# Counting only the lower digit before the first pass of a radix sort, and closing blocks without GpSimd's queue drain

## The chip, the cores and the metric

The kernel runs on one core of one Trainium2 chip. A NeuronCore has five engines: TensorE (PE, matrix products into PSUM), VectorE (DVE), ScalarE (ACT), GpSimd (POOL) and SyncE (SP, which here only issues transfers). They run side by side and wait for one another on semaphores. Transfers are issued by SP, ACT or POOL and are carried out by 16 DMA engines. The metric is the device time of one execution, in microseconds (us).

## The reference

Five graph layers over 50,000 nodes with 256 features and 25,000 edges, each followed by a layer norm. Every layer sums messages over the edges that end in the same node (for the fourth layer: start in it):

```python
N, D, E = 50000, 256, 25000
agg = segment_sum(msgs[src], dst, N) / max(counts, 1)      # layer 0, mean
x = layernorm(x + relu(agg @ W_l.T + b_l + x @ W_r.T) + x)
...
```

The layers that follow are two relational convolutions (one stage), a mean convolution, a GCN convolution and an attention layer with a softmax over the edges of a node.

`dst` and `src` are lists of 25,000 node numbers below 65,536. The kernel needs the edges once in the order of `dst` and once in the order of `src`, and for every node the place of its last edge.

## The kernel before

**Stages.** The program is a row of blocks (`nc.Block`). Inside a block each engine has its own instruction stream; at its end all engines meet in a barrier, and only then does any engine start the next block. The blocks are: weights; a priming block with a few small transfers; sort pass `lo`; sort pass `hi`; `prepare` for each of the two orders (`pd`, `ps`); the relation table; then e0, n0, e1, n1, e2, n2, e3, n3, e4, n4, e5, n5. An edge pass (`e`) gathers 200 x 128 rows by indirect transfers of POOL and writes running sums to DRAM (`seg_d`, `seg_s`); its last act on POOL is to gather one row per partition (`headrow`), correct it, scatter it back, and wait for it to land. A node pass (`n`) fetches batches of 768 nodes and their sums, multiplies, normalises and stores. e5 is the attention pass, written out in `attention_pass`.

**The sort.** It is a radix sort with two digits of 8 bits, of two lists at once (`LISTS = 2`: by `dst`, by `src`). The 25,600 padded edges of a list lie on 128 partitions x `T = 200` columns. A step handles one column of one list: a slot `k = j * TURNS + t`, 8 slots in a ring (`SLOTS`), `ROUNDS = 50` rounds of 8, so 400 slots in all.

In block `lo` the kernel before first runs a **counting loop** (L490 to L495 on DVE, L568 to L574 on PE). Per slot DVE writes two one-hot matrices of 128 x 256, `hot_upper` for the upper digit and `hot_lo` for the lower (helper `one_hot`, L486), and PE multiplies them in two halves into the table `pn`, a 256 x 256 count of both digits per list. Then comes a **middle**: DVE copies the table, scans it, PE sums it in several ways (L581 to L587), DVE makes `base_lo` and `base_hi` (where each value of the lower and of the upper digit begins) and `end_row` (where each node's edges end). SP writes `end_row` to DRAM and reads it back in the layout of the node passes (L444, L450).

Then comes the **pass** proper. For a pair of slots DVE makes `hot_lo`, PE adds `lowerb` times it onto `ph_lo`, DVE multiplies and sums out the rank (L534), ACT turns it into an integer (L549) and copies the record (L547), POOL scatters 128 records to `sorted_lo` (L611), and PE adds `restb` times the one-hot (L601) to close the column. Each slot's buffers come free through semaphores of the slot 8 places earlier: `hot_used` (PE to DVE), `to_ready` (ACT to DVE), `scattered` (landing to ACT). POOL waits at the end of the block until its last scatters have landed. Block `hi` does the same pass with the upper digit, from `sorted_lo` loaded by four transfers into `stage` and turned by PE (L562); it has no counting loop.

Every block is opened by `nc.Block()`. In that form POOL runs a drain of its descriptor queue before it joins the barrier at the block's end.

## Time and profile before

| | |
|---|---|
| median of 3 runs | 6907.13 us (6906.45 to 6920.78) |
| the profiled execution | 6917.4 us, its span 6915.7 us, so 1.7 us lie around the span |
| busy share of the span | PE 64%, PE weight load 45%, DVE 64%, ACT 38%, POOL 68% |
| mean granted TensorE clock | 0.788 of full speed |
| HBM traffic | 200 GB/s over the span |

Times in the views are us from the start of the span, unless marked ns. `<-` after a figure names what ended the idle time before an instruction. Row names drop buffer numbers. In a view by windows PEclk is the granted clock, 0.50 being 1.2 GHz and 1.00 being 2.4 GHz. Drains, semaphore and branch instructions have no rows of their own: a drain is seen as a stretch in which nothing runs.

### The profile page before, as it was taken

How to read it: one execution, taken by the hardware profiler on the slowest of the kernel's cores; microseconds unless marked ns; L12 is line 12 of the kernel's file. 1: busy time of each engine (PE TensorE's matmuls, PEld its weight loads, DVE VectorE, ACT ScalarE, POOL GpSimd, SP SyncE). 2: the span in 40 equal slices, each digit the busy share in tenths (PEclk: the TensorE clock that was granted, in tenths of full speed). 3: DMA queues.
4: the chain of work that ended last, by engine and by line, in shares of the span. 5: the costliest groups of instructions: out<-in, count | busy, mean ns of one | idle time of the engine just before them, and what ended most of it. 6: DMA issues, size and time to landing. Idle time of an engine off the chain costs nothing. (4 is left out here: it accounts for less than half of the span.)

```text
span 6915.7 us, 99690 instructions
## 1 busy us (share of the span) xinstructions
PE 4409.3 (64%) x20439; PEld 3137.6 (45%) x20439; DVE 4441.0 (64%) x12135; ACT 2635.3 (38%) x6623; POOL 4700.4 (68%) x4787
## 2 busy tenths in 40 slices
PE   5755455279798898988989989400006891004988
PEld 1211111057687676776767767300005771003666
DVE  6755455577687885557867766455434666665776
ACT  0133222155465322333225555344442333333555
POOL 0377677447677786777877757677676776776664
PEclk9755555579899999999999999755558996557999
DMA  1000000037799456996559986688777995556998
GB/s 19 6 2 2 6 2 2 8 106 204 250 309 309 143 144 210 305 305 201 144 184 394 394 320 204 212 304 303 242 211 245 310 312 156 156 151 241 362 352 290
DMA packets 559141, 1385.87 MB, mean 200 GB/s; under 512 B 162837, under 2 KB 321234, under 8 KB 559042
## 3 DMA queue, kind: packets, MB, share of 16 engines
q0 software_dynamic: 206240, 498.61, 25.2%
q1 hardware_dynamic: 296066, 578.31, 24.9%
q10 hardware_dynamic: 56736, 308.03, 10.9%
q14 instruction: 85, 0.70, 0.0%
q8 instruction: 14, 0.23, 0.0%
HBM read 913.84 MB, written 470.69 MB: 200 GB/s over the span
## 5 line engine op out<-in xcount | busy, mean ns | idle before, releaser
L1090 POOL DMA_INDIRECT in_n<-seg_d,ends_d x1955 | 1902.8, 973 | 722.9 <-issue 584.7
L1134 ACT COPY xT_n<-ps_n 128x512 f32<-128x512 f32 x975 | 509.1, 595 | 1487.9 <-PE ps_n L1107 1487.9
L1120 PE MATMUL ps_n<-w_g,xT_n 128*128 128x256 f32 x3128 | 766.0, 396 | 50.2 <-DVE u_n L1210 49.4
L1147 ACT ACTIVATE u_n<-u_n,scale_n 128x256 f32<-128x256 f32 x1564 | 796.6, 596 | 1.9 <-ACT u_n L1147 1.9
L1120 PE MATMUL ps_n<-w_root,xT_n 128*128 128x256 f32 x3128 | 763.3, 395 | 47.3 <-DVE u_n L1229 46.7
L1120 PEld LDWEIGHTS ps_n<-w_g,xT_n 128*128 128x128 f32 x3128 | 587.1, 194 | 180.3 <-issue 93.1
L1120 PEld LDWEIGHTS ps_n<-w_root,xT_n 128*128 128x128 f32 x3128 | 585.7, 194 | 174.8 <-issue 94.8
L1229 DVE TENSOR_TENSOR u_n<-ps_n,in_n 128x512 f32<-128x512 f32 x588 | 402.3, 684 | 400.0 <-DMA in_n<-seg_d,ends_d 269.8
L611 POOL DMA_INDIRECT sorted_lo<-outrec_lo,to_lo x400 | 383.2, 958 | 322.8 <-ACT to_lo L549 287.4
L1107 PE MATMUL ps_n<-ident,in_n 128*128 128x128 f32 x3910 | 487.1, 275 | 124.3 <-DVE in_n L1190 60.2
L1107 PEld LDWEIGHTS ps_n<-ident,in_n 128*128 128x128 f32 x3910 | 452.8, 142 | 160.1 <-DVE in_n L1190 61.6
L877 DVE TENSOR_TENSOR prod_e<-ps_e,msg_e 128x512 f32<-128x512 f32 x800 | 512.1, 681 | 10.1 <-issue 4.3
L978 PE MATMUL ps_e<-acc_e,carry_d 128*128 128x260 f32 x8 | 3.3, 503 | 795.3 <-DVE acc_e L898 794.5
L1252 DVE BATCH_NORM_STATS2 stats_n<-u_n 128x6 f32<-128x512 f32 (+1 forms) x784 | 496.6, 688 | 2.4
L797 POOL DMA_INDIRECT rows_e<-x,gather_d x400 | 382.5, 956 | 147.6 <-issue 80.3
L1090 POOL DMA_INDIRECT in_n<-seg_s,ends_s x391 | 388.7, 994 | 129.2 <-issue 118.8
L852 ACT ACTIVATE msg_e<-rows_e,w_rel 128x256 f32<-128x256 f32 x400 | 203.2, 508 | 537.5 <-DMA rows_e<-y,gather_d 269.0
L1120 PE MATMUL ps_n<-w_wr,xT_n 128*128 128x256 f32 x1564 | 371.9, 396 | 49.5 <-DVE u_n L1229 48.7
L967 PE MATMUL ps_e<-prod_e,ident 128*128 128x256 f32 x1600 | 379.9, 380 | 0.0
L978 PEld LDWEIGHTS ps_e<-acc_e,carry_d 128*128 128x128 f32 x8 | 1.4, 218 | 797.2 <-DVE acc_e L898 796.1
L1120 PEld LDWEIGHTS ps_n<-w_wr,xT_n 128*128 128x128 f32 x1564 | 303.8, 198 | 102.4 <-issue 47.7
L797 POOL DMA_INDIRECT rows_e<-in_x_dram,gather_d x200 | 198.8, 994 | 218.3 <-POOLq L1304 157.7
(365 smaller groups left out, 9491.6 us busy)
## 6 DMA issues: line engine op xcount, KB each, us to landing
in_n<-x SPq DMA_DIRECT2D x195, 768.0 KB
in_n<-x SPq DMA_DIRECT2D x130, 780.0 KB
x<-u_n ACTq DMA_DIRECT2D x130, 768.0 KB
y<-u_n ACTq DMA_DIRECT2D x130, 768.0 KB
in_n<-y SPq DMA_DIRECT2D x130, 768.0 KB
seg_d<-acc_e SPq DMA_DIRECT2D x600, 130.0 KB
seg_d<-res_e SPq DMA_DIRECT2D x400, 130.0 KB, 3.1
x<-u_n ACTq DMA_DIRECT2D x65, 780.0 KB
```

Source lines behind the costliest of these rows:

```text
L611: pool.indirect_dma_start(out=targets[j][:, :], out_offset=bass.IndirectOffsetOnAxis(ap=to[:, k:k + 1], axis=0), in_=out_rec[:, k, :], in_ ...
L797: pool.indirect_dma_start(out=rows[:, k, :], out_offset=None, in_=table[:, :], in_offset=bass.IndirectOffsetOnAxis(ap=o.gather[:, n:n + 1] ...
L852: act.activation(msg[:, k, :], rows[:, k, 0:D], ACT.Copy, scale=w).then_inc(msg_ready[k].sem, 1)
L877: ins = dve.tensor_tensor(prod[:, k % BUFS, h * 512:(h + 1) * 512].rearrange("p (i b o) -> p i b o", i=2, o=4), rel_ps[:, 2 * (k % 2) + h, ...
L967: ins = pe.matmul(out_ps[:, k % BUFS, :], ident[:, :], src[:, j * D:(j + 1) * D], start=(j == 0), stop=(j == parts - 1))
L1090: pool.indirect_dma_start(out=inp[s][0][0:pp, q, :], out_offset=None, in_=ins[0][0][:, :], in_offset=bass.IndirectOffsetOnAxis(ap=o.ends[0 ...
L1107: last = pe.transpose(turn_ps[:, g, z:z + pp], inp[s][1][0:pp, 2 * g + q, c * P:(c + 1) * P], ident[0:pp, 0:pp])
L1120: last = pe.matmul(out_ps[0:pp, g, q * D:(q + 1) * D], xT[:, s % 2, g, z:z + pp], matrix[:, c, :], start=(bias is None and c == 0), stop=( ...
L1134: last = act.copy(xT[:, s % 2, g, 0:m * D], turn_ps[:, g, 0:m * D])
L1147: last = act.activation(u[s][0:pp, q, 0:D], u[s][0:pp, q, 0:D], ACT.Identity, bias=scale[0:pp, s, q, 1:2], scale=scale[0:pp, s, q, 0:1])
L1229: dve.tensor_tensor(us[0:pp, a:b, :], o_ps, ag[0:pp, a:b, 0:D], ALU.add).then_inc(row_ready[g].sem, 1)
L1252: last = dve.bn_stats(stats[0:pp, s, 6 * g:6 * g + 6], two)
```

## The change

Three things change. The counting loop makes and counts only the lower digit: one one-hot per slot on DVE, and one matmul per slot on PE, `onesb` times `hot_lo`, into 256 columns of `ph_lo`, in place of two. `base_lo` is made from that alone. The table `pn` is then built inside the pass: DVE makes `hot_upper` next to `hot_lo`, PE runs the two half matmuls between the `lowerb` and the `restb` matmul of a slot, and after the pass's loop DVE and PE do the rest of the former middle (`base_hi`, `end_row`), before the block ends. The transfers of `end_row` and of `ends` move from block `lo` to block `hi`, behind the loads of `stage`; `end_row` lives on between the blocks. Last, every block is opened with `no_gpsimd_drain=True`: POOL joins the barrier without the drain of its queue.

The first edit stands at all 8 places that open a block:

```diff
-            block = tmp.enter_context(nc.Block())
+            block = tmp.enter_context(nc.Block(no_gpsimd_drain=True))
```

SyncE in a sort pass (`digit` is 1 in block `hi`):

```diff
-                        sp.wait_ge(ends_ready.sem, ends_ready.at(1))
+                    if digit:
                         for j, e in enumerate((ends_d, ends_s)):
                             for h in range(2):
                                 sp.dma_start(e[h * P * 256:(h + 1) * P * 256, :].rearrange("(p c) a -> p (c a)", p=P), end_row[:, 2 * j + h, :]).then_inc(cleared.sem, 16)
```

VectorE in a sort pass:

```diff
                                 dve.wait_ge(hot_used[k].sem, hot_used[k].at(i))
-                                dve.tensor_scalar(hot_upper[:, k, :], iota[:, :], dig_upper[:, j, bass.ds(i * TURNS + t, 1)], None, ALU.is_equal)
                                 one_hot(i, t, j, count_hot_ready)
                         dve.wait_ge(pe_step.sem, pe_step.at(1))
+                        link(dve, dve.tensor_copy(total[:, :, :], ph[:, 0, 1, :].rearrange("p (j d) -> p j d", j=LISTS)))
+                        for j in range(LISTS):
+                            link(dve, dve.tensor_tensor_scan(base_lo[:, j, :], ones[:, 0:1].broadcast_to([P, D]), total[:, j, :], 1.0, ALU.mult, ALU.add))
+                        link(dve, dve.tensor_tensor(base_lo[:, :, :], base_lo[:, :, :], total[:, :, :], ALU.subtract))
+                        marks["base"] = chain.base
+
+                    with dve.Fori(0, ROUNDS) as i:
+                        for t in range(TURNS):
+                            for j in range(LISTS):
+                                k = j * TURNS + t
+                                dve.wait_ge(hot_used[k].sem, hot_used[k].at(i + counting))
+                                if not digit:
+                                    dve.tensor_scalar(hot_upper[:, k, :], iota[:, :], dig_upper[:, j, bass.ds(i * TURNS + t, 1)], None, ALU.is_equal)
+                                one_hot(i, t, j, hot_ready)
...
+                    if not digit:
+                        dve.wait_ge(pe_step.sem, pe_step.at(2))
                         link(dve, dve.tensor_copy(count[:, :, :].rearrange("p (j h) d -> p j (h d)", h=2), pn[:, :, :]))
```

TensorE in a sort pass:

```diff
-                                for h in range(2):
-                                    ins = pe.matmul(pn[:, j, h * 256:(h + 1) * 256], hot_upper[:, k, h * P:(h + 1) * P], hot[:, k, :], start=False, stop=False)
-                                ins.then_inc(hot_used[k].sem, 1)
...
+                                pe.matmul(ph[:, 0, 1, j * D:(j + 1) * D], onesb[:, :], hot[:, k, :], start=False, stop=False).then_inc(hot_used[k].sem, 1)
+                        pe.matmul(ph[:, 0, 1, :], identb[:, :], both(zero_b), start=False, stop=True).then_inc(pe_step.sem, 1)
                         pe.wait_ge(chain.sem, marks["base"])
...
+                                if not digit:
+                                    for h in range(2):
+                                        pe.matmul(pn[:, j, h * 256:(h + 1) * 256], hot_upper[:, k, h * P:(h + 1) * P], hot[:, k, :], start=False, stop=False)
                                 pe.wait_ge(rank_ready[k].sem, rank_ready[k].at(i + 1))
                                 pe.matmul(ph[:, j, 0, 0:D], restb[:, :], hot[:, k, :], start=False, stop=True, skip_group_check=True).then_inc(hot_used[k].sem, 1)
...
-                            for h in range(2):
-                                pe.matmul(ph[:, j, 1, 0:D], ones[:, :], count[:, 2 * j + h, :], start=(h == 0), stop=(h == 1))
```

VectorE in block `lo`, from the end of the counting loop to the first slots of the pass. Before (L494 and L486 are the two one-hots of a slot, L490 the counting loop's end, L498 to L520 the middle, L524 the pass's loop):

```order
L494 TENSOR_SCALAR hot_upper<-iota,dig_upper 128x256
L486 REGISTER_ALU
L486 TENSOR_SCALAR hot_lo<-iota,dig_lo 128x256
L490 REGISTER_ALU
L490 COMPARE_AND_BRANCH
L498 COPY count<-pn 128x1024
L500 SCALAR_TENSOR_TENSOR upto<-ones,count 128x256 x4
L501 COPY part_total<-upto 128x4
L503 TENSOR_SCALAR total_diag<-ident,part_total 128x128 x4
L507 COPY total<-ph_lo 128x512
L509 SCALAR_TENSOR_TENSOR base_lo<-ones,total 128x256 x2
L510 TENSOR_TENSOR base_lo<-base_lo,total 128x512
```

The same place of the same engine now (line numbers of the changed program: L485 is the helper of the one-hot, L489 the counting loop's end, L507 the upper one-hot, L513 the rank):

```order
L485 TENSOR_SCALAR hot_lo<-iota,dig_lo 128x256
L489 REGISTER_ALU
L489 COMPARE_AND_BRANCH
L495 COPY total<-ph_lo 128x512
L497 SCALAR_TENSOR_TENSOR base_lo<-ones,total 128x256 x2
L498 TENSOR_TENSOR base_lo<-base_lo,total 128x512
L501 UNCONDITIONAL_BRANCH
L501 ISA
L507 ISA
L507 TENSOR_SCALAR hot_upper<-iota,dig_upper 128x256
L485 REGISTER_ALU
L485 TENSOR_SCALAR hot_lo<-iota,dig_lo 128x256
```

Between the two loops only the copy, the two scans and the subtraction for `base_lo` are left; the upper one-hot has moved into the pass.

TensorE in the pass of block `lo`, one pair of slots. Before (L597 is the `lowerb` matmul, L601 the `restb` matmul):

```order
L597 MATMUL ph_lo<-hot_lo,lowerb 128x256 x2
L601 MATMUL ph_lo<-hot_lo,restb 128x256 x2
L597 MATMUL ph_lo<-hot_lo,lowerb 128x256 x2
L601 MATMUL ph_lo<-hot_lo,restb 128x256 x2
L592 REGISTER_ALU
L592 COMPARE_AND_BRANCH
L398 UNCONDITIONAL_BRANCH
```

TensorE now, the last pair of a round and what follows the loop (L586 `lowerb`, L591 the table, L593 `restb`, L398 the block's end):

```order
L586 MATMUL ph_lo<-hot_lo,lowerb 128x256 x2
L591 MATMUL pn<-hot_lo,hot_upper 128x256 x2
L593 MATMUL ph_lo<-hot_lo,restb 128x256
L591 MATMUL pn<-hot_lo,hot_upper 128x256 x2
L593 MATMUL ph_lo<-hot_lo,restb 128x256
L581 REGISTER_ALU
L581 COMPARE_AND_BRANCH
L596 MATMUL pn<-zero_b,identb 128x512 x2
L601 MATMUL ph_lo<-part_total,lower 128x1
L602 MATMUL ph_lo<-part_total,lower 128x1
L603 MATMUL ph_lo<-part_total,ones 128x1
L605 MATMUL ph_lo<-total_diag,ones 128x128 x2
```

A pair has eight matmuls where it had four, with the table's in front of each `restb` matmul, and the loop is followed by the former middle's matmuls, without those that summed `count`.

SyncE at the start of block `hi` now (L433 are the loads of `stage`, which stood there alone; the others stood in block `lo`, behind the middle):

```order
L433 DMA stage<-sorted_lo 100x512 x4
L443 DMA all_ends_d<-end_row 128x256 x2
L443 DMA all_ends_s<-end_row 128x256 x2
L447 DMA ends_d<-all_ends_d 128x65x6
L449 DMA ends_d<-all_ends_d 80x1
```

The eight transfers of the ends now stand behind the four loads for which PE waits.

## Rows read from the trace of the kernel before

**Rows 1.** Timeline of the counting loop, VectorE: start, us, engine, line, operation; first and last one-hot.

```profile
85.18 0.28 DVE L494 TENSOR_SCALAR hot_upper<-iota,dig_upper 128x256 bf16<-128x256 bf16 x1 [0.35 <-DVE dig_upper L481]
...
241.70 0.28 DVE L486 TENSOR_SCALAR hot_lo<-iota,dig_lo 128x256 bf16<-128x256 bf16 x1
```

**Rows 2.** Timeline of the middle, between counting loop and pass, cut.

```profile
242.27 0.60 PE L576 MATMUL pn<-zero_b,identb 128*128 128x512 bf16 x2
242.90 1.23 DVE L498 COPY count<-pn 128x1024 f32<-128x1024 f32 x1 [0.92 <-PE pn L576]
...
249.87 2.05 PE L585 MATMUL ph_lo<-count,ones 128*128 128x256 f32 x4
...
256.73 0.69 DVE L507 COPY total<-ph_lo 128x512 f32<-128x512 f32 x1 [8.21 <-PE ph_lo L587]
...
259.63 0.69 DVE L507 COPY total<-ph_lo 128x512 f32<-128x512 f32 x1
...
267.07 0.75 DVE L520 TENSOR_SCALAR end_row<-upto,part_total 128x1024 int32<-128x1024 f32 x1
```

**Rows 3.** Timeline of the first pairs of the pass, TensorE's matmuls that close them.

```profile
270.79 0.74 PE L601 MATMUL ph_lo<-hot_lo,restb 128*128 128x256 bf16 x2 [0.41 <-DVE junk_lo L534]
...
272.27 0.74 PE L601 MATMUL ph_lo<-hot_lo,restb 128*128 128x256 bf16 x2 [0.32 <-DVE junk_lo L534]
```

**Rows 4.** Groups by line and form within the pass (270 to 800): busy us, mean ns.

```profile
L611 POOL DMA_INDIRECT sorted_lo<-outrec_lo,to_lo x400 | 383.2, 958 | 322.8 <-ACT to_lo L549 287.4 <-issue 21.7 <-ACT outrec_lo L547 13.7
...
L486 DVE TENSOR_SCALAR hot_lo<-iota,dig_lo 128x256 bf16<-128x256 bf16 x398 | 103.9, 316 | 4.0
```

**Rows 5.** Windows: a stretch inside the pass; PEclk is the third figure from the end.

```profile
400.00:500.00 100.00, 50.71 (x159) 16.35 (x159) 51.75 (x240) 34.48 (x168) 75.91 (x80) 0.50 0.03 2
```

**Rows 6.** Timeline of the steady pass: three scatters of POOL, and the one-hots within the second.

```profile
506.82 0.95 POOL L611 DMA_INDIRECT sorted_lo<-outrec_lo,to_lo  x1 [0.30 <-issue]
508.08 0.96 POOL L611 DMA_INDIRECT sorted_lo<-outrec_lo,to_lo  x1 [0.30 <-ACT outrec_lo L547]
...
508.83 0.48 DVE L486 TENSOR_SCALAR hot_lo<-iota,dig_lo 128x256 bf16<-128x256 bf16 x2
...
509.34 0.95 POOL L611 DMA_INDIRECT sorted_lo<-outrec_lo,to_lo  x1 [0.30 <-ACT to_lo L549]
```

**Rows 7.** Timeline from the end of block `lo` to the start of `hi`.

```profile
758.58 0.40 PE L601 MATMUL ph_lo<-hot_lo,restb 128*128 128x256 bf16 x1 [0.86 <-DVE junk_lo L534]
...
775.69 0.96 POOL L611 DMA_INDIRECT sorted_lo<-outrec_lo,to_lo  x1 [0.30 <-issue]
785.05 1.45 SPq L434 DMA_DIRECT2D stage<-sorted_lo  x4
...
792.07 2.28 PE L562 MATMUL ph_hi<-ident,stage 100*128 100x100 f32 x12 [33.09 <-DMA stage<-sorted_lo]
```

**Rows 8.** Transfers by line: kind, count, median us from issue to landing.

```profile
sorted_lo<-outrec_lo,to_lo POOLq DMA_INDIRECT x400, 2.1
```

**Rows 9.** Timeline at the end of block `hi` and of edge pass e0.

```profile
1306.22 0.96 POOL L611 DMA_INDIRECT by_src<-outrec_hi,to_hi  x1 [0.30 <-issue]
1315.55 0.36 SPq L657 DMA_DIRECT2D prv_pd<-by_dst  x1
...
1745.59 1.03 POOL L827 DMA_INDIRECT seg_d<-headrow_e,head_d  x1 [7.23 <-DVEq L933]
1756.50 0.38 DVE L1265 MEMSET cnt_nodes<- 128x391 f32 x1 [11.82 <-PEq L765]
```

**Rows 10.** Timeline at a block's end that follows no transfer of POOL (`pd` to `ps`).

```profile
1395.83 0.34 DVE L722 COPY rel<-cur_pd 128x200 f32<-128x200 f32 x1
1396.64 0.32 SPq L657 DMA_DIRECT2D prv_ps<-by_src  x1
```

**Rows 11.** Timeline at the end of node pass n0: the last VectorE work, then POOL.

```profile
2278.70 2.60 DVE L1275 RECIPROCAL dinv<-cnt_nodes 128x391 f32<-128x391 f32 x1 [6.92 <-ACT cnt_nodes L1171]
...
2282.47 0.95 POOL L797 DMA_INDIRECT rows_e<-x,gather_d  x1 [23.61 <-POOLq L1049]
```

More of the change, by code:

```diff
@@ L334, in gnn_kernel @@
             edge_key = sb("edge_key", [1, 4], F32, tmp)
-            block = tmp.enter_context(nc.Block())
+            block = tmp.enter_context(nc.Block(no_gpsimd_drain=True))
             @block.vector
@@ L379, in gnn_kernel @@
         base_hi = sb("base_hi", [P, LISTS, D])
+        end_row = sb("end_row", [P, LISTS * 2, 256], I32)
         def sort_pass(name, digit, targets):
@@ L426, in sort_pass @@
                 marks = {}
-                block = tmp.enter_context(nc.Block())
+                block = tmp.enter_context(nc.Block(no_gpsimd_drain=True))
                 @block.sync
@@ L452, in sort_pass @@
                 load[0].close(16 * n_load)
-                if not digit:
+                if digit:
                     cleared.close(64 + 64)
@@ L520, in _ @@
                         link(dve, dve.tensor_scalar(end_row[:, :, :], upto[:, :, :], part_total[:, 0, :], None, ALU.add))
-                        dve.sem_inc(ends_ready.sem, 1)
-                        marks["base"] = chain.base
-                    with dve.Fori(0, ROUNDS) as i:
-                        for t in range(TURNS):
-                            for j in range(LISTS):
-                                k = j * TURNS + t
-                                dve.wait_ge(hot_used[k].sem, hot_used[k].at(i + counting))
-                                one_hot(i, t, j, hot_ready)
-                            for j in range(LISTS):
-                                k = j * TURNS + t
-                                dve.wait_ge(places_ready[k].sem, places_ready[k].at(i + 1))
-                                dve.wait_ge(to_ready[k].sem, to_ready[k].at(i))
-                                dve.scalar_tensor_tensor(junk[:, j, :], ph[:, j, 0, 0:D], 1.0, hot[:, k, :], ALU.mult, ALU.mult, accum_out=rank[:, k:k + 1]).then_inc(rank_ready[k].sem, 1)
                 if not digit:
                     ready.close(1)
-                    ends_ready.close(1)
                 @block.scalar
@@ L567, in _ @@
                             pe.matmul(pn[:, j, :], identb[:, :], both(zero_b), start=True, stop=False)
+                        pe.matmul(ph[:, 0, 1, :], identb[:, :], both(zero_b), start=True, stop=False)
                         with pe.Fori(0, ROUNDS) as i:
@@ L599, in _ @@
                                 k = j * TURNS + t
+                                if not digit:
+                                    for h in range(2):
+                                        pe.matmul(pn[:, j, h * 256:(h + 1) * 256], hot_upper[:, k, h * P:(h + 1) * P], hot[:, k, :], start=False, stop=False)
                                 pe.wait_ge(rank_ready[k].sem, rank_ready[k].at(i + 1))
                                 pe.matmul(ph[:, j, 0, 0:D], restb[:, :], hot[:, k, :], start=False, stop=True, skip_group_check=True).then_inc(hot_used[k].sem, 1)
+                    if not digit:
+                        for j in range(LISTS):
+                            ins = pe.matmul(pn[:, j, :], identb[:, :], both(zero_b), start=False, stop=True)
+                        ins.then_inc(pe_step.sem, 1)
+                        pe.wait_ge(chain.sem, marks["totals"])
+                        for j in range(LISTS):
+                            pe.matmul(ph[:, j, 0, 0:1], lower[:, :], part_total[:, 2 * j, :], start=True, stop=True)
+                            pe.matmul(ph[:, j, 0, 1:2], lower[:, :], part_total[:, 2 * j + 1, :], start=True, stop=False)
+                            pe.matmul(ph[:, j, 0, 1:2], ones[:, :], part_total[:, 2 * j, :], start=False, stop=True)
+                            for h in range(2):
+                                ins = pe.matmul(ph[:, j, 2, h * P:(h + 1) * P], ones[:, :], diag[:, 2 * j + h, :], start=True, stop=True)
+                        ins.then_inc(pe_step.sem, 1)
                 @block.gpsimd
@@ L621, in sort_pass @@
                     scattered[k].close(16 * ROUNDS)
-                pe_step.close(1 if digit else 2)
+                pe_step.close(1 if digit else 3)
         sort_pass("lo", 0, sorted_lo)
@@ L651, in prepare @@
                 marks = {}
-                block = tmp.enter_context(nc.Block())
+                block = tmp.enter_context(nc.Block(no_gpsimd_drain=True))
                 @block.sync
@@ L789, in edge_pass @@
                 marks = {}
-                block = tmp.enter_context(nc.Block())
+                block = tmp.enter_context(nc.Block(no_gpsimd_drain=True))
                 @block.gpsimd
@@ L1059, in node_pass @@
                 eps = eps_col[:, 0:1] if kind == "sage" else eps_col[:, 1:2]
-                block = tmp.enter_context(nc.Block())
+                block = tmp.enter_context(nc.Block(no_gpsimd_drain=True))
                 def view(a, n, pp, r):
@@ L1367, in attention_pass @@
                 marks = {}
-                block = tmp.enter_context(nc.Block())
+                block = tmp.enter_context(nc.Block(no_gpsimd_drain=True))
                 @block.gpsimd
```

33 lines of the change are left out of this document (12 added, 21 removed).

## The prediction

> **What bounds the kernel now.** The chain that ended last names no single engine, because every block ends in a barrier: the time is the sum of the blocks, and what counts is what each waits for. So I read the timeline block by block, from the front.
>
> The counting loop is bound by DVE. Its first one-hot starts at 85.18 and its last ends at 241.98 [rows 1], 156.8 us for 800 one-hots, 0.196 each. PE makes two matmuls per slot in that time.
>
> Then comes the middle, in which POOL does nothing: from 241.98 to the end of `end_row` at 267.82 [rows 2], 25.8 us in which DVE and PE take turns.
>
> The pass is bound by POOL. A scatter takes 958 ns, mean of 400 [rows 4], and starts follow each other every 1.26 us (506.82, 508.08, 509.34), with the same 0.30 us between them whatever is named as releaser [rows 6]. Nothing on DVE or PE sets that. When the pass begins and their buffers are free, DVE and PE close a pair of slots every 1.48 us (270.79 to 272.27) [rows 3], where POOL needs 2.53 for two scatters. So they run ahead until the ring of 8 slots holds them: PE's last matmul is at 758.58, POOL's last scatter starts at 775.69 [rows 7], 17.1 us later.
>
> At the ends of blocks there are holes. The last scatter of `lo` starts at 775.69, lands about 2.1 us later [rows 8], and the next block's first work is at 785.05 [rows 7]. In `hi` it is 1306.22 and 1315.55, and after e0's last scatter 1745.59 and 1756.50 [rows 9]. A block's end without a transfer of POOL before it costs 0.47 us (1396.17 to 1396.64) [rows 10]. What is left of the hole of `hi`, 9.33 - 2.1 - 0.47 = 6.8 us, is the drain.
>
> **The change part by part.**
>
> *Counting loop.* 400 of the 800 one-hots go: 400 x 0.196 = 78.4 us remain, if DVE still sets the pace. PE's part halves too, one matmul per 0.196 us as before, so it can follow as it does now. What could be exposed is the loop's branch, now once per 8 one-hots instead of 16; the rows show no hole for it now, and if each of 50 rounds lost 0.3 us (the step POOL shows between two instructions, as a bound) it would be 15. I take 0. Gain 78.4, between 63 and 78.
>
> *Middle.* What stays is the wait for PE's closing matmul (now 0.92 from 241.98 to 242.90, of it 0.60 for two of 512 columns; I take 0.7 for one), and one trio of copy, scans and subtraction, 259.63 - 256.73 = 2.9 us [rows 2]. So 3.6 of the 25.8 remain: gain 22.2.
>
> *The pass of `lo`.* Per pair DVE gets two one-hots (2 x 0.196), PE four matmuls of 256 columns. The granted clock there is 0.50, that is 1.2 GHz [rows 5], and two such matmuls span 0.74 [rows 3], so one that follows another adds less than 0.37, about 0.2 (256 columns at 1.2 GHz). Two of the four stand in front of the first `restb`, while DVE still works out the rank; the other two in front of the second, where they delay it by up to 0.3. The pair's own period becomes about 1.48 + 0.4 + 0.3, at most 2.2 us, under POOL's 2.53. I cost the pass at 0: the scatters hide it, and that cover ends where a pair passes 2.53; from there each 0.1 us costs 200 x 0.1 = 20 us. PE's stretch of 50.7 us busy in 100 [rows 5] leaves room.
>
> *Tail of `lo`.* The rest of the middle now begins after the last `restb`, at 758.58 in the old time. Closing matmuls for `pn` to about 760; from the copy of the table (242.90) to the first copy out of `ph_lo` (256.73) 13.8 us, less the two groups L585 that fall away (2.05 each as a span, partly overlapped, I take 1.5 each), so 10.8; then from 259.63 to 267.82 8.2 [rows 2]. The end is near 779.0. The last scatter lands near 777.8, so the new wait, the barrier for DVE's tail, ends 1.2 us later and hides nothing else: every engine stands behind it. The next block begins near 779.5 instead of 785.05: gain 5.6 (6.8 if the tail were short, 3 if its fp32 work on DVE runs slower beside POOL).
>
> *Transfers.* The eight ends transfers now queue behind the `stage` loads of `hi`. PE waits only for the loads, which take from 785.05 to 792.07 [rows 7]. By their shapes `end_row` has 512 KB and the loads 800 KB; sharing the engines evenly they could add up to 7.0 x 512 / 800 = 4.5 us; they are queued behind, so 0.3. Their landing is hidden by the pass of `hi`, 400 more scatters at 1.26 us.
>
> *Drains.* Where POOL arrives last, the drain was exposed: `hi` 6.8; e0 to e4 and the attention pass all end with the same scatter, wait and hole. For e0 it is 10.91 - 2.1 - 0.47 = 8.3 [rows 9]; the landing of its 1 KB rows may be slower than 2.1, so 8.0, six times: 48. Where POOL is done early the drain is hidden: after n0 POOL had been idle 23.61 us when it started again, and DVE's last work ended only at 2281.30 [rows 11]; so with the other node passes, where nothing is gained.
>
> Sum: 78.4 + 22.2 + 5.6 + 6.8 + 48.0 - 0.3 = 160.7 us. From the profiled execution, 6917.4 - 160.7 = 6756.7. That execution was 10.3 us above the median of the runs shown, so the median should be 6907.1 - 160.7 = 6746.
>
> **The rivals.**
>
> *The drain's time comes back.* If the drain waits for something that the next block's first gather needs as well, the 54.8 us of `hi` and the edge passes stay: 6801. For it: nothing in the views says what the drain does. Against it: the 268.9 us from 506.82 to 775.69 [rows 6, 7] are 213 steps of 1.262 us, so POOL makes no such pause between scatters within a block, and nothing is outstanding once the last has landed.
>
> *DVE's added one-hots hold up POOL.* In the pass a one-hot takes 316 ns [rows 4] where it took 280 in the counting loop [rows 1], so the two engines do meet somewhere. If each of 400 more one-hots stopped POOL for its 0.28 us, the pass would grow by 112: 6858. Against it: the scatter within which two one-hots run takes 0.96 and is followed after 1.26, the one without any takes 0.95 and is followed after 1.26 [rows 6]. The Trainium skill speaks for this rival (SBUF — State Buffer, section "Who interferes with whom"): a `tensor_scalar` in a two-port mode takes the port pair that GpSimd needs for its descriptors, and the other blocks fully. By that rule the pass would pay the 112 or a part of it; the trace, with 1.26 in both cases, does not show POOL paying, and I go by the trace.
>
> *The pair becomes the bound of the pass (slower than before).* If the added work did not overlap at all, a pair would take 1.48 + 2 x 0.28 + 4 x 0.40 [rows 1, 3, 7] = 3.64, the pass 200 x (3.64 - 2.53) = 222 us more, and the kernel 6968. It decides against the change from 2.53 + 161 / 200 = 3.33 us per pair. Against it: PE's matmuls run in the time that DVE needs for the rank, and DVE idles almost half of the pass, 51.75 us busy in 100 [rows 5].
>
> *The counting loop does not halve.* If the branch or PE's handshake set its pace, up to 15 us less: 6761, which lies within my range.
>
> **How the numbers follow.** The likely case has 84% with its own range of 6736 to 6764. The drain that comes back has 7%, POOL held up 6%, the pair as the bound 3%. The range 6734 to 6780 leaves out the last three, except POOL held up in a small part (20 us would be 0.05 per scatter), and takes in the counting loop's 15. A change of 0.2% is 14 us, about what a measurement of this kernel can tell from none. Faster by more than that are all cases but the last: 96%, with 1% within it taken off for a pair period near the 3.33; slower 3%.
>
> **What would show it.** Right: the counting loop in 78 to 80 us with DVE at 0.196 per one-hot; 3.6 us from its last one-hot to `base_lo`; scatters of `lo` still every 1.26 us; DVE's `end_row` about 1 us after the last scatter lands; next block 0.5 after that; holes after `hi` and after each edge pass shorter by 6.8 to 8 us. Wrong: a step above 1.26 us between scatters of `lo`, POOL waiting for ACT's `to_lo` early in the pass, a long first gather after an edge pass, or `stage` landing later than 7 us after its issue.

## The result

The changed kernel takes 6754.2 us (median of 4 runs, 6744.6 to 6759.4) where the kernel before takes 6906.8 in the same comparison: ratio 0.9773, 95% interval 0.9756 to 0.9791, so 152.6 us less. Run again on another occasion it took 6750.2 (median of 5 runs, 6740.5 to 6766.4), ratio 0.9776 (0.9761 to 0.9791). The forecast was 6746, range 6734 to 6780.

The profiled execution of the changed kernel took 6744.6, the fastest of its four, and has a span of 6742.8. The one of before was 10 us above its median. The two spans therefore differ by 172.9 us, some 20 more than the medians do. Block by block I use both profiles, but a difference of some us in a single block has to come back in a second profile before I believe it.

Line numbers have moved by up to 5: the scatter is L616 (L611 before), the one-hot of the lower digit L485, the one of the upper digit L507.

The timeline from the counting loop to the pass, VectorE only (start us, duration us, engine, line, operation, output and inputs, and in brackets the idle time ahead and what ended it):

```profile
83.15 0.48 DVE L485 TENSOR_SCALAR hot_lo<-iota,dig_lo 128x256 bf16<-128x256 bf16 x2 [0.35 <-DVE dig_upper L480]
...
160.96 0.67 DVE L485 TENSOR_SCALAR hot_lo<-iota,dig_lo 128x256 bf16<-128x256 bf16 x3
162.34 0.69 DVE L495 COPY total<-ph_lo 128x512 f32<-128x512 f32 x1 [0.71 <-PE ph_lo L577]
163.06 1.42 DVE L497 TENSOR_TENSOR_SCAN base_lo<-ones,total 128x256 f32<-128x256 f32 x2
164.51 0.69 DVE L498 TENSOR_TENSOR base_lo<-base_lo,total 128x512 f32<-128x512 f32 x1
165.53 0.28 DVE L507 TENSOR_SCALAR hot_upper<-iota,dig_upper 128x256 bf16<-128x256 bf16 x1 [0.32 <-DVE base_lo L498]
```

The counting loop runs from 83.15 to 161.63, 78.5 us for 400 one-hots, 0.196 each as before [rows 1]. From there to the end of `base_lo` at 165.20 it is 3.57 us, where the middle took 25.8 [rows 2]. Both are as forecast (78.4 and 3.6).

The end of the block, all engines, cut:

```profile
674.64 1.02 POOL L616 DMA_INDIRECT sorted_lo<-outrec_lo,to_lo  x1 [0.30 <-issue]
...
675.97 1.00 POOL L616 DMA_INDIRECT sorted_lo<-outrec_lo,to_lo  x1 [0.30 <-issue]
...
677.28 1.08 POOL L616 DMA_INDIRECT sorted_lo<-outrec_lo,to_lo  x1 [0.30 <-issue]
...
679.54 0.75 DVE L538 TENSOR_SCALAR end_row<-upto,part_total 128x1024 int32<-128x1024 f32 x1
680.83 2.25 SPq L433 DMA_DIRECT2D stage<-sorted_lo  x4
...
687.95 2.28 PE L565 MATMUL ph_hi<-ident,stage 100*128 100x100 f32 x12 [16.14 <-DMA stage<-sorted_lo]
```

The last scatter starts at 677.28 and the next block's first load at 680.83: 3.55 us, where it was 9.36 [rows 7]. `end_row` ends at 680.29, 0.54 ahead of that load. So VectorE's tail is what ends the block now, by 1.0 us: in `hi`, which has no such tail, the same hole is 2.56 us (below). PE starts on what the loads bring 7.12 us after their issue, 7.02 before, although the ends transfers now stand behind them.

The ends of `hi` and of edge pass e0, the counterparts of [rows 9]:

```profile
1201.93 0.96 POOL L616 DMA_INDIRECT by_src<-outrec_hi,to_hi  x1 [0.30 <-issue]
1204.49 0.34 SPq L662 DMA_DIRECT2D prv_pd<-by_dst  x1
...
1636.17 1.03 POOL L832 DMA_INDIRECT seg_d<-headrow_e,head_d  x1 [7.13 <-DVEq L938]
1639.18 0.38 DVE L1270 MEMSET cnt_nodes<- 128x391 f32 x1 [3.93 <-PEq L770]
...
1639.69 0.99 POOL L1095 DMA_INDIRECT in_n<-seg_d,ends_d  x1 [2.49 <-POOLq L770]
1640.98 0.95 POOL L1095 DMA_INDIRECT in_n<-seg_d,ends_d  x1 [0.30 <-issue]
```

The holes are 2.56 and 3.01 us in place of 9.33 and 10.91: 6.8 and 7.9 less. The first gather of the next block takes 0.99 us and the second follows 1.29 later, so nothing of the drain comes back there.

At the end of node pass n0 there is nothing to gain, as [rows 11] said. VectorE's last work and POOL's first after it:

```profile
2156.27 2.60 DVE L1280 RECIPROCAL dinv<-cnt_nodes 128x391 f32<-128x391 f32 x1 [6.92 <-ACT cnt_nodes L1176]
...
2160.40 0.95 POOL L802 DMA_INDIRECT rows_e<-x,gather_d  x1 [23.19 <-issue]
```

The end even costs a little more now: from the end of VectorE's instruction to POOL's start it is 1.53 us, where it was 1.17 [rows 11]. In the kernel with drains in the node passes alone, below, the next block again starts 0.49 us behind that instruction, as before, and not 0.86. So it is the form of the block's end without the drain; why it takes longer there is not shown.

What the forecast did not have is in the pass of `lo`. Groups by line and form from 160 to 1350 us (count, busy us, mean ns of one, idle time ahead by what ended it); both sort passes send the same kind of scatter:

```profile
L616 POOL DMA_INDIRECT sorted_lo<-outrec_lo,to_lo x400 | 387.5, 969 | 222.1 <-ACT to_lo L552 199.5 <-issue 20.4 <-ACT outrec_lo L550 2.1
L616 POOL DMA_INDIRECT by_src<-outrec_hi,to_hi x200 | 191.6, 958 | 61.0 <-ACT to_hi L552 57.9 <-issue 2.7 <-ACT outrec_hi L550 0.3
L616 POOL DMA_INDIRECT by_dst<-outrec_hi,to_hi x200 | 191.5, 957 | 80.4 <-ACT to_hi L552 74.7 <-issue 4.9 <-ACT outrec_hi L550 0.9
```

A scatter of `lo` takes 969 ns now, 958 before [rows 4]; in `hi` it is 958 in both kernels. From the first start (169.19) to the last (677.28) it is 508.1 us for 399 steps, 1.273 each, where before it was 503.9 (271.8 to 775.7), 1.263. That is 4.2 us.

The timeline shows where. One-hots and scatters, four steps:

```profile
301.25 0.28 DVE L507 TENSOR_SCALAR hot_upper<-iota,dig_upper 128x256 bf16<-128x256 bf16 x1
301.45 0.28 DVE L485 TENSOR_SCALAR hot_lo<-iota,dig_lo 128x256 bf16<-128x256 bf16 x1
...
301.69 0.96 POOL L616 DMA_INDIRECT sorted_lo<-outrec_lo,to_lo  x1 [0.30 <-ACT to_lo L552]
...
302.96 0.95 POOL L616 DMA_INDIRECT sorted_lo<-outrec_lo,to_lo  x1 [0.30 <-ACT to_lo L552]
...
303.57 0.37 DVE L507 TENSOR_SCALAR hot_upper<-iota,dig_upper 128x256 bf16<-128x256 bf16 x1
303.77 0.28 DVE L485 TENSOR_SCALAR hot_lo<-iota,dig_lo 128x256 bf16<-128x256 bf16 x1
...
304.16 0.28 DVE L485 TENSOR_SCALAR hot_lo<-iota,dig_lo 128x256 bf16<-128x256 bf16 x1
304.22 1.06 POOL L616 DMA_INDIRECT sorted_lo<-outrec_lo,to_lo  x1 [0.30 <-issue]
```

The scatter at 302.96 has one-hots running within it and takes 0.95; there it is the one-hot that is stretched, 0.37 for 0.28. The scatter at 304.22 starts 0.06 us after a one-hot has, and takes 1.06. Such a scatter comes about once in seven: 55 of the 400 take more than 975 ns (in the kernel before 4), and the 400 together lie 4.3 us above 958 each.

The granted clock, by windows (the third figure from the end):

```profile
200.00:300.00 100.00, 83.18 (x316) 31.27 (x315) 64.69 (x314) 34.18 (x166) 76.22 (x79) 0.51 0.03 2
400.00:500.00 100.00, 70.49 (x314) 27.59 (x313) 64.83 (x316) 34.19 (x166) 76.22 (x79) 0.77 0.03 2
```

TensorE is granted 0.77 from 400 to 500, where it was 0.50 [rows 5]. POOL's figures in the two windows are the same, so the clock is worth nothing in this pass as long as POOL sets its step.

The blocks one by one, from each one's first instruction to the next one's, worked out from the timelines (changed kernel minus the profile of before):

| | forecast | first profile | second profile |
|---|---|---|---|
| `lo` | -106.2 | -101.6 | -102.2 |
| `hi` | -6.5 | -6.8 | -6.2 |
| five edge passes and attention | -48.0 | -50.5 | -52.2 |
| six node passes | 0 | -11.8 | -6.3 |
| the short blocks ahead of `lo` and behind `hi` | 0 | -2.2 | +1.2 |

### The profile page after: what moved, and what is told of

Read it like the earlier page. It is cut to its first block and busy times, and to the rows that moved or that the text cites. A ratio compares the mean times of both kernels' runs of the same rounds, so it can differ in the third digit from the quotient of the medians.

```text
span 6742.8 us, 100535 instructions
## 1 busy us (share of the span) xinstructions
PE 4443.8 (66%) x20833; PEld 3182.9 (47%) x20833; DVE 4435.5 (66%) x12135; ACT 2635.8 (39%) x6623; POOL 4688.8 (70%) x4787
## 5 line engine op out<-in xcount | busy, mean ns | idle before, releaser
L1125 PEld LDWEIGHTS ps_n<-w_g,xT_n 128*128 128x128 f32 x3128 | 582.0, 193 | 181.4 <-issue 94.6
L616 POOL DMA_INDIRECT sorted_lo<-outrec_lo,to_lo x400 | 387.5, 969 | 222.1 <-ACT to_lo L552 199.5
```

The source lines that it names most:

```text
L616: pool.indirect_dma_start(out=targets[j][:, :], out_offset=bass.IndirectOffsetOnAxis(ap=to[:, k:k + 1], axis=0), in_=out_rec[:, k, :], in_ ...
L1125: last = pe.matmul(out_ps[0:pp, g, q * D:(q + 1) * D], xT[:, s % 2, g, z:z + pp], matrix[:, c, :], start=(bias is None and c == 0), stop=( ...
```

## The experiments

**The drains alone.** The kernel before, with every block opened as

```
-            block = tmp.enter_context(nc.Block())
+            block = tmp.enter_context(nc.Block(no_gpsimd_drain=True))
```

> The kernel before with the one argument of the change that closes all blocks without the queue drain, and nothing else. Theory: the drain costs what the holes behind the last scatter show, 6.8 us each after lo and hi and about 8 to 8.4 in the six passes that end with POOL's scatter, 62 us in all; in the node passes it is hidden. So 6907 - 62 = 6845 us (ratio 0.991), holes after lo and hi of 2.6 us in place of 9.4 and 9.3, after e0 of 3.0 in place of 10.9, and the passes themselves unchanged, scatter mean in lo 958 ns. Rival A, the drain's time comes back in the next block's first gather: 6907, holes as small but the first gather longer by the same 7 to 8 us. Rival B, the node passes gain too (the changed kernel's were 11.8 us shorter in sum in its one profile): 6833.

Measured: 6843.8 us against 6908.2 before in the same comparison, ratio 0.9910 (0.9894 to 0.9927), 64.3 us less. The end of its block `lo`:

```profile
776.56 0.95 POOL L611 DMA_INDIRECT sorted_lo<-outrec_lo,to_lo  x1 [0.30 <-issue]
777.82 0.96 POOL L611 DMA_INDIRECT sorted_lo<-outrec_lo,to_lo  x1 [0.30 <-issue]
780.38 0.69 SPq L434 DMA_DIRECT2D stage<-sorted_lo  x2
```

The hole is 2.56 us, 6.8 less. The holes of the edge and attention passes fall by 7.9 to 8.4 each, the first gather behind e0 takes 0.99 us, and the scatters of `lo` keep their mean of 958 ns. So the drain costs what the holes showed and does not come back; rival A is out. The median, 1.2 us below the forecast of 6845, speaks against rival B (6833), though in the one profile the node passes are 9.9 us shorter in sum.

The trace has one more witness, which the views leave out: it records the drain itself, as an instruction DRAIN on POOL. In the kernel before these are, in us:

| end of block | DRAIN of POOL |
|---|---|
| priming block | 0.72 |
| `lo`, `hi` | 6.75 each |
| e0 to e4 | 7.89 each |
| attention | 8.38 |
| n0 to n5 | 22.3, 23.9, 9.7, 24.3, 23.9, 12.0 |

The changed kernel has none of them. Without those of the node passes they add up to 62 us, beside the 64.3 measured. The drains of the node passes are the longest of all and still cost nothing: that of n0 runs from 2245.1 to 2267.4, and VectorE's last instruction ends at 2281.30.

**The counting alone.** The changed kernel with `nc.Block()` as before, in all blocks (the edit above, the other way round).

> The changed kernel with the queue drain kept at every block's end, so that only the counting is changed. Theory: the counting loop gives 78.4 and the middle 22.2; the tail of lo, 3 us after the last scatter's start, lies beside the drain of 6.8 to 7, so the whole of it is hidden and the hole after lo is again 9.4; the scatters of lo cost 4.2 us more than before. 6907 - 78.4 - 22.2 + 4.2 = 6811 us (ratio 0.986). If drains and counting did not add up, because the two tails overlap in another way (the drain starting only after DVE's tail), the hole after lo would be 3.5 + 7 = 10.5 and the time 6812, which the time alone can't tell from the first; the hole can. Rival: if the rise of 4.2 us in the pass came from the missing drains, the scatter mean of lo falls back to 958 ns and the time to 6807.

Measured: 6816.2 us, ratio 0.9864 (0.9847 to 0.9882), 92.0 less. The end of `lo`:

```profile
680.25 1.09 POOL L616 DMA_INDIRECT sorted_lo<-outrec_lo,to_lo  x1 [0.30 <-issue]
...
682.51 0.75 DVE L538 TENSOR_SCALAR end_row<-upto,part_total 128x1024 int32<-128x1024 f32 x1
...
689.75 3.33 SPq L433 DMA_DIRECT2D stage<-sorted_lo  x4
```

`end_row` ends at 683.26, and the block 6.5 us later: the drain covers the tail, and the hole is 9.50 us, not 10.5. The block `lo` is 96.6 us shorter than in the profile of before, where the expectation summed to 96.4. Its scatters take 969 ns with the drains in place, so the missing drains are not what lengthens them. The median lies 5 us above the 6811 of the expectation, within the interval of 12 us to either side. The two halves of the change, 64.3 and 92.0, add up to 156.3; the whole gave 152.6 and 155.8.

**Drains back in the node passes.** The changed kernel with `nc.Block()` in `node_pass` alone.

> The changed kernel with the queue drain put back in the node passes n0 to n5 alone, where POOL has no transfer of its own left when DVE ends. Theory: the drain runs beside DVE's last work and is hidden there, so nothing changes: 6754 us (6745 to 6760). Rival: the node passes' shorter times in the changed kernel's profile (11.8 us in sum, against the kernel before) came from the drain, even where it lies beside other work: 6766, with node passes as long as in the kernel before.

Measured: 6745.9 us (6743.1 to 6750.2), ratio 0.9766 (0.9750 to 0.9783). Nothing is lost, and the rival's 6766 lies outside all of its runs. The node passes are 10.8 us shorter in sum here, with their drains; in the kernel with the counting alone, which has all drains, they are 4.0 shorter. With the drains alone, and so without the changed counting, they are 9.9 shorter too. Their shorter times in the profile of the changed kernel therefore follow neither half of the change. They differ from run to run, and lie 4.0 to 16.5 us in sum below the one profile of before in every other profile; that profile was 10 us above its median, and no second one of the same kernel was kept to show that its node passes are long by chance.

**The added one-hot reads from PSUM.**

```
+                        link(dve, dve.tensor_copy(ph[:, 1, 1, 0:D], iota[:, :]))
...
-                                    dve.tensor_scalar(hot_upper[:, k, :], iota[:, :], dig_upper[:, j, bass.ds(i * TURNS + t, 1)], None, ALU.is_equal)
+                                    dve.tensor_scalar(hot_upper[:, k, :], ph[:, 1, 1, 0:D], dig_upper[:, j, bass.ds(i * TURNS + t, 1)], None, ALU.is_equal)
```

> The changed kernel, where in the pass of lo DVE's added one-hot reads the row of numbers from PSUM (copied there once) and not from SBUF. Everything else stays. Observation to be explained: one scatter in about ten of lo takes 1.05 us and not 0.96, 4.2 us in sum, and it is one during which or just before which one-hots run. Theory (DVE holds the memory port that POOL needs, when both operands of a one-hot lie in SBUF): the added one-hot can't take the port any more, so the scatters return to a mean of 958 ns, the pass of lo to 504 us, and the kernel to 6750; the one-hot itself gets slower, 0.3 to 0.4 us, which the pass hides. Rival A (more work of any kind on DVE or PE in the pass lengthens a scatter, through memory and not through the port): scatter mean stays at 969 ns, 6754. Rival B (one-hots of the lower digit alone, which stay as they are, do it because the added ones shift them in time): 969 as well.

Measured: 6737.8 us (6737.0 to 6743.2), ratio 0.9759 (0.9742 to 0.9775). VectorE's groups by line and form from 200 to 600 us, and POOL's in the pass:

```profile
L508 DVE TENSOR_SCALAR hot_upper<-ph_lo,dig_upper 128x256 bf16<-128x256 f32 x322 | 154.3, 479 | 3.7
...
L485 DVE TENSOR_SCALAR hot_lo<-iota,dig_lo 128x256 bf16<-128x256 bf16 x322 | 89.7, 279 | 0.0
```

```profile
L617 POOL DMA_INDIRECT sorted_lo<-outrec_lo,to_lo x400 | 385.2, 963 | 221.9 <-ACT to_lo L553 185.0 <-issue 22.9 <-ACT outrec_lo L551 14.0
```

The one-hot from PSUM takes 479 ns in place of 298, and VectorE is busier than before; yet the scatters get shorter, 963 for 969. That is against rival A (more work of any kind). It is also not the theory's whole: 5 ns stay. In this kernel the long scatters are those behind a one-hot of the lower digit, which still reads from SBUF:

```profile
294.21 0.28 DVE L485 TENSOR_SCALAR hot_lo<-iota,dig_lo 128x256 bf16<-128x256 bf16 x1
294.32 1.00 POOL L617 DMA_INDIRECT sorted_lo<-outrec_lo,to_lo  x1 [0.30 <-ACT to_lo L553]
```

So rival B has a part in it, and a large one. In the changed kernel itself, of the 54 scatters that started 0.04 to 0.12 us behind a one-hot, 50 had one of the lower digit there and only 4 an added one: the added one-hots cost mostly by moving the old ones into the scatters' way. The operand changed the rhythm of VectorE too, so the time saved does not size the port's part. The scatters that follow a one-hot from PSUM do; they are counted below, where the account comes to the pass of `lo`.

**Both again, side by side.** The changed kernel unaltered, and the one with the PSUM operand, on one chip.

> The changed kernel once more, unaltered, so that the next runs have it on their own chip. Its ratio to the kernel before was 0.9773 (0.9756 to 0.9791) and should be that again: 6750 to 6756. Its profile shows what wanders from run to run by itself: the theory says the node passes do, by up to 8 us each, while the counting loop (78.5), the middle (3.6) and the holes behind the last scatters (2.6 to 3.2, after lo 3.5) stay to 0.1 us. Rival: the node passes are 12 us shorter in sum than in the profile of before because of the change; then they are so here as well, each by what it was.

> The kernel whose added one-hot reads from PSUM, again, beside the changed one on the same chip. The first time its scatters in lo took 963 ns in the mean, where the changed kernel has 969 to 972 and the one before 958: a bit more than half of the excess was gone, 2.4 us, and the medians stood 8 us apart (6737.8 against 6745.9 of the changed kernel with drains in the node passes). Theory, the port explains the scatters alone: 2 to 4 us less than the changed kernel, ratio between the two 0.9995. Rival: there is a second effect as large, and the difference is 8 us again, ratio 0.9988; then some other block must be shorter in its profile each time. Rival: no difference, the scatters' 963 included, had it been wander.

Measured: 6750.2 us (0.9776) and 6751.0 (0.9775, 0.9761 to 0.9788). The 8 us by which the first run lay below the changed kernel with drains in the node passes (6745.9) did not come again. The scatters again differ, 969 against 966 ns, but in the second of these runs all scatters were 3 to 4 ns longer, those of `hi` 961 in the mean. The clean measure is therefore the pass of `lo` against the pass of `hi` of the same run, 399 steps each, below. By it the kernel with the PSUM operand is 2.5 us shorter both times, which the whole kernel's runs can't show. In the second profile of the changed kernel the node passes are 6.3 us shorter than in that of before, and not 11.8; the counting loop (78.5), `lo`'s last hole (3.55) and `hi`'s (2.56) are the same to 0.1.

**One and three more one-hots per slot.** The changed kernel with `x` over 1, then 3:

```
+                    spare = sb("spare", [P, SLOTS, 3, D], BF16, tmp)
...
+                                    for x in range(3):
+                                        dve.tensor_scalar(spare[:, k, x, :], iota[:, :], dig_upper[:, j, bass.ds(i * TURNS + t, 1)], None, ALU.is_equal)
```

> The changed kernel with one more one-hot of the upper digit per slot in the pass of lo, 400 in all, written to a tile that nobody reads. DVE then has 3 x 0.28 + 0.42 + 0.08 = 1.34 us busy per slot beside POOL's 1.26, so a pair takes 2.7 us where POOL needs 2.53 if nothing on DVE overlaps, as DVE is in order: the pass becomes bound by DVE, 200 x 0.15 = 30 us longer if one-hots take 0.28 to 0.30 each, and 0 if their starts follow at 0.196 as in the counting loop (3 x 0.196 + 0.5 = 1.09 per slot, a pair 2.2). Theory (starts at 0.196): pass still POOL's, scatter excess 4 to 9 us in place of 4.3, kernel 6754 to 6760. Rival (full time of each counts): 6785. Rival (every added one-hot holds POOL up by its whole time, the form of it that I gave a chance in the prediction): 6754 + 112 = 6866.

> The same with three more one-hots per slot, 1200 in all. By starts at 0.196 a slot has 5 x 0.196 + 0.5 = 1.48 us on DVE, and a pair, with the wait for the rank's matmuls that it can't hide, 2.97 to 3.3. The cover by POOL's scatters ends at 2.53 per pair, so the pass grows by 200 x (2.97 to 3.3 - 2.53) = 88 to 154 us: 6842 to 6908, POOL's waits name ACT's to_lo, and the gap between scatters is no longer 1.27. Theory: 6854 (pair 3.03). Rival, the port: scatters get longer themselves, mean above 1.0 us, and the kernel beyond 6908. If the pair's own period in the changed kernel were what the prediction took as its rival (3.64), the changed kernel could not have the pass of 508 us that it has, so that rival has fallen already; this run sizes how far the cover reaches.

Measured: 6759.5 us (0.9789, 0.9774 to 0.9804) and 6843.1 (0.9910, 0.9894 to 0.9925), 9 and 93 us above the changed kernel beside them. POOL's group with one more, then with three more:

```profile
L619 POOL DMA_INDIRECT sorted_lo<-outrec_lo,to_lo x400 | 393.2, 983 | 220.9 <-ACT to_lo L555 198.0 <-issue 21.9 <-ACT outrec_lo L553 0.9
```

```profile
L619 POOL DMA_INDIRECT sorted_lo<-outrec_lo,to_lo x400 | 414.3, 1036 | 268.9 <-ACT to_lo L555 199.5 <-issue 69.4
```

With one more, the pass is still POOL's; POOL's idle time sums to 221 us as before, and only the scatters have grown. With three more, VectorE is the bound. The window inside the pass:

```profile
400.00:500.00 100.00, 70.84 (x275) 33.89 (x273) 94.57 (x481) 32.38 (x145) 70.60 (x69) 0.50 0.02 1
```

VectorE is busy 94.6 of 100 us and POOL makes 69 scatters in place of 79. The step is 1.458 us, a pair 2.92. Of the 77.8 us by which this pass is longer than that of `hi`, the longer scatters make 400 x (1.036 - 0.958) = 31 and the waits for the rest. The scatter mean is beyond the 1.0 that I had given the port as a rival, but the time stays far below that rival's 6908: I had 6854, from a pair of 3.03.

**One wait less for POOL.** The changed kernel without

```
-                            pool.wait_ge(record_ready[k].sem, record_ready[k].at(i + 1))
```

> The changed kernel, where POOL waits before each of the 800 scatters of the two sort passes for ACT's to alone, and not for ACT's outrec as well, which ACT has written before to. One wait less in POOL's program per scatter, everything else as before. The runs so far say that both sort passes are bound by POOL's own step: 1.263 us, of which the scatter takes 0.958 and 0.305 lie between, with the same gap whatever is named as releaser. Theory: a wait that is long fulfilled still costs POOL time, some part of the 0.305; if three instructions (two waits and the empty one that carries the last) share it evenly, a third, 0.1 us, goes, 80 us over both passes: 6670. Rival A, the fulfilled wait is free, and the gap is the transfer's own: 6751, step 1.263 still. Rival B, the step gets shorter but the pair of slots does not follow: the step of lo stays above that of hi, since in lo a pair needs 2.2 to 2.5 us, and POOL's waits there name ACT's to.

Measured: 6752.9 us, ratio 0.9769 (0.9755 to 0.9783), the same as the changed kernel. The median step stays 1.263 in both passes. A wait that is already fulfilled costs POOL nothing between scatters, and my theory of 80 us is wrong. The trace shows what the edit did: it records both waits as one semaphore instruction of 98 ns on POOL, and the single wait as one of 17 ns. So no instruction fell away, 81 ns of one did, and the step did not follow. What the 0.30 us are made of stays open, since one wait and the empty instruction are still there.

The pass of `lo` against that of `hi`, first to last scatter, worked out from the timelines of each profile:

| kernel | one-hots per slot | `lo` us | `hi` us | difference |
|---|---|---|---|---|
| before | 1 | 503.9 | 503.9 | -0.1 |
| drains alone | 1 | 503.8 | 503.8 | 0.0 |
| changed | 2 | 508.1 | 503.8 | 4.3 |
| changed, again | 2 | 508.0 | 503.8 | 4.2 |
| counting alone | 2 | 508.2 | 503.9 | 4.3 |
| drains in node passes | 2 | 509.3 | 505.1 | 4.2 |
| one wait less | 2 | 508.3 | 503.9 | 4.4 |
| PSUM operand | 1 and 1 from PSUM | 505.7 | 504.0 | 1.8 |
| PSUM operand, again | 1 and 1 from PSUM | 506.8 | 505.0 | 1.8 |
| one more | 3 | 513.7 | 505.0 | 8.7 |
| three more | 5 | 581.6 | 503.9 | 77.8 |

## Why the prediction was right, and where it missed

**Counting loop and middle.** Right to the tenth: 78.5 and 3.57 us against 78.4 and 3.6. The 15 us that the loop's branch might have cost did not appear.

**Pass of `lo`, costed at 0: this step failed, by 4.2 us.** I had read from [rows 6] that POOL does not pay when one-hots run within a scatter. That holds. But whether POOL or VectorE pays depends on who started first, and by how much. For each scatter of `lo` I took the last one-hot that had started before it, and sorted by the lead, the time from the one's start to the other's. Excess is what a scatter took above the mean of `hi` in the same run.

| kernel | scatters with a lead of 0.04 to 0.12 us | their mean excess, ns | together, us | pass of `lo` less `hi`, us |
|---|---|---|---|---|
| before | 0 | | 0 | -0.1 |
| changed | 54 | 75 | 4.1 | 4.3 |
| changed, again | 58 | 68 | 3.9 | 4.2 |
| one more | 144 | 59 | 8.5 | 8.7 |
| three more | 322 | 92 | 29.6 | 77.8, with the waits |

In the changed kernel the 42 with a shorter lead and the 304 with a longer one lay within 1 ns of 958 in the mean. So the cost comes from how often the two meet in one phase, and the old kernel's rows could not show it, as they never met so. That the number of meetings sets the cost is shown by these counts. Why it is this stretch is not, and its edges are not the same everywhere: with three more one-hots 10 scatters had a lead under 0.04 and an excess of 99 ns.

The kind of operand decides. In the two profiles with the PSUM operand 46 and 48 scatters had a one-hot from PSUM 0.04 to 0.12 us ahead, and their mean excess was 0 ns in both; 42 and 34 had one from SBUF there, with 37 and 35 ns. It is the same the other way round. A one-hot from SBUF that starts 0.50 to 0.70 us into a scatter takes 0.36 us in the mean in the changed kernel (187 of them), and 0.38 in the kernel before (144), where the others take 0.28. One from PSUM takes 0.48 there (52 of them) as everywhere else. The two operands differ both in where they lie and in their type, bf16 or fp32; which of the two counts no run separates.

The Trainium skill (SBUF — State Buffer, section "Who interferes with whom") says of a VectorE instruction in a two-port mode and a GpSimd instruction that whichever of the two issues first holds the shared pair of ports for its whole instruction, and that the other fully blocks. No row shows in which mode a one-hot ran. The trace agrees that the later one pays: the one-hot within a scatter is stretched from 0.28 to 0.37, and the scatter behind a one-hot from 0.96 to 1.06. It does not agree with the whole instruction. A scatter blocked until the one-hot's end would have gained 0.22 us (0.28 less the 0.06 by which the one-hot was ahead), and gained 0.10; the one-hot at 303.57 had 0.34 us of the scatter still before it, and was stretched by 0.09. The measurement decides.

As the rival of 112 us this was far too large, by a factor of 27; as the sentence "POOL held up in a small part" it is what happened, at 0.01 us per scatter. By the letter it also met a sign that I had named for being wrong, a step above 1.26: the mean is 1.273, though the median is still 1.263.

**The pair's period**, which I put at "about 1.48 + 0.4 + 0.3, at most 2.2 us", came out shorter. TensorE's matmuls that close the pairs at the start of the pass:

```profile
168.18 0.40 PE L593 MATMUL ph_lo<-hot_lo,restb 128*128 128x256 bf16 x1
168.63 0.27 PE L593 MATMUL ph_lo<-hot_lo,restb 128*128 128x256 bf16 x1
169.73 0.28 PE L593 MATMUL ph_lo<-hot_lo,restb 128*128 128x256 bf16 x1
170.12 0.28 PE L593 MATMUL ph_lo<-hot_lo,restb 128*128 128x256 bf16 x1
```

168.63 to 170.12 is 1.49, 168.18 to 169.73 is 1.55. These are among the shortest, and they are not a fair match for the 1.48 of [rows 3]: from 168.4 on TensorE is granted 1.00, and a matmul of 256 columns takes 0.28, where the kernel before had 0.50 throughout its pass. Taken from VectorE's last instruction of each pair, the first twelve pairs follow each other every 1.66 us in the mean, and every 1.57 in the kernel before. The one pair of the changed counting that was closed wholly at 0.50, in the run of the counting alone (its second pair, 171.18 to 172.96), took 1.78; with one more one-hot per slot two pairs at 0.50 took 2.10 and 2.15. So at either level the period stays under the 2.2 I had allowed. The miss changed nothing, as all these figures lie under POOL's 2.53. Three more one-hots per slot, six per pair, brought the pair to 2.92 and ended the cover. So the cover is real, and its end lies between one and three more; that it is at 2.53 no run pins down.

**Tail of `lo`.** The forecast was that the tail would end 1.2 us behind the last scatter's landing, gain 5.6. Measured: 1.0 us behind what `hi`'s end needs, gain 9.36 - 3.55 = 5.8. POOL's last three scatters, beside the fp32 work of the tail, take 1.00 to 1.08 us, 0.2 more in all. PE starts on `stage` 7.12 us after its issue and not 7.02, 0.1 later where 0.3 was forecast. The bound of 7 us that I had set as a sign of being wrong was already passed by the kernel before.

**Drains.** The six passes gave 7.9 to 8.4 each in their holes, 48 in all as forecast; the blocks as a whole were 50.5 and 52.2 shorter, of which the rest was not found again with any regularity (42.5 to 55.7 over the kernels without drains). One term was missing: the block ahead of `lo` ends in a drain too, of 0.72 us, and is 0.6 to 0.8 us shorter in every kernel without them. That drains are hidden in the node passes is shown by the run that has them there.

**The sum.** The terms as measured in the first profile (`lo` 101.6, `hi` 6.8, edge passes and attention 50.5, the block ahead of `lo` 0.8, less 0.4 in the blocks behind `hi`) make 159.3, against 160.7. The medians give 152.6 and 155.8, and the measurement's interval is about 12 us to either side. What stays open is the difference of 4 to 7 us between the terms and the medians: by the intervals it can be nothing, and the one profile of before, a long one, may overstate the blocks that it is compared with.

None of the experiments shows a version that beats the changed kernel: drains in the node passes (6745.9), the PSUM operand (6737.8, then 6751.0) and one wait less (6752.9) have ratios (0.9766, 0.9759 and 0.9775, 0.9769) whose intervals overlap with those of its own two, 0.9773 and 0.9776.

## What to carry to other kernels

Where blocks end in a barrier, measure the hole behind the last transfer of each, and compare it with a block's end that follows no transfer: the difference is what the end of the queue costs, and it is paid only where that engine comes last. Work that is added beside a bound engine is free only as long as the pair's period stays under that engine's, and even then the bound engine may pay where the two meet: look for the phase in which an instruction starts just ahead of it, since rows in which they merely overlap say nothing, and count the old instructions too, which the added ones shift. For effects of some us in a kernel of milliseconds, a second pass of the same kind in the same run is a better yardstick than the whole time.

## What the runs showed of the hardware that was not expected

- A fulfilled wait on POOL is free between scatters: step 1.263 us with two waits and with one, although the semaphore instruction takes 98 ns with two and 17 with one.
- The drain of POOL's queue took 6.75 us behind the scatters of a sort pass, 7.89 at the end of an edge pass and 9.7 to 24.3 in the node passes, where it was hidden.
- A one-hot of 256 columns takes 0.28 us from SBUF in bf16 and 0.48 from PSUM in fp32, and lengthens a scatter behind it, or is stretched within one, only in the first form.
- The granted clock of a pass need not repeat. In the changed kernel TensorE was busy 83 of 100 us at 0.51 early in the pass and 70 at 0.77 later; in the second profile it was 0.67 from 400 to 500, and with one more one-hot 0.50. The low figure is 1.2 GHz; 0.67 and 0.77 are stretches in which the grant went to and fro between 1.2 and 2.4 GHz. The pass took 508 us both times.
- All scatters of a run can be 3 to 4 ns longer than in another run (means of `hi` of 958 or 961), which makes 1.2 us per 400.
